# First attention: VectorE takes the products out of PSUM onto a running context, GpSimd only forms remainders

## The chip, the cores and the metric

The kernel runs on one core of a Trainium2 chip. The metric is the device time of one launch in microseconds (us). The engines named here are TensorE (PE in the profile; PEld is its loading of weights), VectorE (DVE), ScalarE (ACT), GpSimd (POOL) and the DMA queue of SyncE (SP). Each runs its own list of instructions in order and waits on semaphores for the others.

## The reference

Two graph-attention layers run on x of shape (8, 2048, 256), with residuals and normalizations. The change lies in the attention of the first layer, which has 4 heads of width 64 and takes a softmax of its own in each chunk of 256 keys; the chunks' results are added up:

```python
scores = jnp.einsum('bhnd,bhjcd->bhnjc', q, kc) / jnp.sqrt(jnp.asarray(Dh, dtype=q.dtype))
scores = jnp.clip(scores, -10.0, 10.0)
scores = jnp.where(mask == 0, jnp.asarray(-10.0, scores.dtype), scores)
attn = jax.nn.softmax(scores, axis=-1)          # over c, the 256 keys of a chunk
ctx = jnp.einsum('bhnjc,bhjcd->bhnd', attn, vc)  # summed over the chunks j
```

## The kernel before

The kernel is a row of stages, each a block in which all engines take part: projection, `attend_layer0`, `finish_layer0`, preparation of the second layer, second attention. The change touches `attend_layer0` alone.

The work of `attend_layer0` is cut into 1024 units. A unit is 512 queries (QG) of one head against one chunk of 256 keys. Eight units (NCH, the chunks) make a group, which is one output of 512 queries; four groups make a head (32 units); two heads make one pass of the loop (BODY_UNITS = 64 units); PAIR_COUNT = 16 passes make the stage. So there are 128 groups. The loops are written out unit by unit within a pass, and hardware loops run over the passes.

A unit goes through the engines thus:

- PE, `scores` (L596): four matmuls of 512 columns write the scores to `s_ps`, a ring of two.
- DVE, `mask` (L680): one scalar_tensor_tensor over 128x1024 elements reads `s_ps` and an int8 mask and writes the clipped scores to `probs`, a ring of eight (P_RING).
- ACT, `exponentials` (L647): the exponential, in place in `probs`.
- The float32 probabilities are cut for the matmul into their upper 16 bits, which PE reads in place, and a float16 remainder `rest`. Of 16 units, 8 have their remainder formed by DVE (L690), 5 by GpSimd (L724), and in 3, marked "PE" in SPLIT_BY, no remainder is formed and PE multiplies in float32.
- PE, `products`: 24 short matmuls (L623, L624, L626), or 8 in float32 (L616, 16 instructions in the trace), give for 4 tiles (QT) of 128 queries the 64 weighted sums and, as a 65th column, the sum of the probabilities, in `o_ps`, a ring of four (O_RING).
- ACT, `copy_sums` (L655): copies the 128x260 result out of PSUM into `sums`.
- For each group of eight units: DVE takes the reciprocal of the 32 sums (L695, `invert`); GpSimd multiplies the 2048 sums by it (L736, `scale`), and adds the eight chunks up in three steps (L747 twice, L753; `halve`), the last of which writes `context`, which SP stores to memory.

The order within an engine is written out by hand. PE gives the scores of unit u+5 (AHEAD) and then the products of unit u. DVE masks unit u+2 (MASK_AHEAD), then forms the remainder of unit u if it is one of its own, then takes a reciprocal where one is due. ACT takes the exponential of unit u+4, then the copy of unit u. GpSimd forms its remainders, and fits one of the four steps of the group before in behind them. What holds back what: `scores` of unit v waits until unit v-2 is masked (`masked`); `mask` of unit v waits for its scores and until the products of unit v-8 are done (`probs_free`); `products` of unit u wait for the remainder and until the result of unit u-4 has left PSUM (`sums_free`).

Of the kernel before, what the change touches and what calls it, by code (L numbers as in the profile page):

```python
# [6 lines left out]
ALU = mybir.AluOpType  # L7
# [13 lines left out]
H = 4  # L21
# [439 lines left out]
def attend_layer0(nc, c, s, B, N):  # L461
# [17 lines left out]
    AHEAD = 5  # L479
    EXP_AHEAD = 4  # L480
    MASK_AHEAD = 2
    assert BODY_UNITS % P_RING == 0 and NCH % O_RING == 0 and AHEAD < P_RING and PAIR_COUNT > 2
    with ExitStack() as ctx:
# [9 lines left out]
        sums = [sb(f"sums{i}", [P, NCH * QT, DV], F32) for i in range(2)]  # L493
        inverse = [sb(f"inverse{i}", [P, NCH * QT], F32) for i in range(2)]
        scaled = sb("scaled", [P, NCH * QT, DH], F32)
# [9 lines left out]
        rest_dve = sem("rest_dve")  # L505
        rest_pool = sem("rest_pool")
        probs_free = sem("probs_free")
        summed = sem("summed")
        sums_free = sem("sums_free")
        inverse_ready = sem("inverse_ready")  # L510
        group_free = sem("group_free")
        pool_step = sem("pool_step")
        context_ready = sem("context_ready")
# [3 lines left out]
        LEVELS = NCH.bit_length() - 1  # L517
        assert NCH == 1 << LEVELS and LEVELS >= 1

        def unit(u):  # L520
# [4 lines left out]
        SPLIT_BY = [("DVE", "Pool", "DVE", "Pool", "DVE", "PE", "Pool", "DVE",  # L525
                     "DVE", "Pool", "DVE", "Pool", "PE", "DVE", "PE", "DVE")[u % 16] for u in range(BODY_UNITS)]

        def rest_count(it, u):

            mine = [x == SPLIT_BY[u] for x in SPLIT_BY]  # L530
            ready = {"DVE": rest_dve, "Pool": rest_pool}[SPLIT_BY[u]]
            return ready, sum(mine) * it + sum(mine[:u + 1])

        @block.sync
        def _(sp):
# [47 lines left out]
        def _(pe):  # L583
# [16 lines left out]
            def products(it, u):  # L600
# [3 lines left out]
                in_float32 = SPLIT_BY[u] == "PE"  # L604
                if in_float32:
                    pe.wait_ge(probs_ready, BODY_UNITS * it + u + 1)
                else:
                    rest_ready, count = rest_count(it, u)
                    pe.wait_ge(rest_ready, count)
                pe.wait_ge(sums_free, BODY_UNITS * it + u + 1)  # L610
# [30 lines left out]
        @block.scalar  # L641
        def _(act):
            def exponentials(it, u):
                if u >= BODY_UNITS:
                    it, u = it + 1, u - BODY_UNITS
                act.wait_ge(masked, BODY_UNITS * it + u + 1)
                nc.scalar.activation(probs[u % P_RING][:], probs[u % P_RING][:], ACT.Exp, bias=c.exp_bias[:],  # L647
                                     scale=SCALE).then_inc(probs_ready, 1)

            def copy_sums(it, u):  # L650
                g = u // NCH
                if u % NCH == 0:
                    act.wait_ge(group_free, GROUPS * it + g + 1)
                act.wait_ge(probs_free, P_RING + BODY_UNITS * it + u + 1)
# [3 lines left out]
            act.sem_inc(sums_free, O_RING)  # L658
            for u in range(EXP_AHEAD):
                exponentials(0, u)  # L660
            with act.Fori(0, PAIR_COUNT - 1) as it:
                for u in range(BODY_UNITS):
                    exponentials(it, u + EXP_AHEAD)
                    copy_sums(it, u)
            for u in range(BODY_UNITS):
                if u + EXP_AHEAD < BODY_UNITS:
                    exponentials(PAIR_COUNT - 1, u + EXP_AHEAD)
                copy_sums(PAIR_COUNT - 1, u)

        @block.vector  # L670
        def _(dve):
            LATE = 2

# [11 lines left out]
            def take_rest(it, u):  # L685
                if SPLIT_BY[u] != "DVE":
                    return
                dve.wait_ge(probs_ready, BODY_UNITS * it + u + 1)
                p = probs[u % P_RING]
                nc.vector.tensor_tensor(rest[u % P_RING][:], p[:], p[:].bitcast(BF16)[:, :, 1::2], ALU.subtract  # L690
                                        ).then_inc(rest_dve, 1)

            def invert(it, g):
                dve.wait_ge(sums_free, O_RING + BODY_UNITS * it + NCH * (g + 1))
                nc.vector.reciprocal(inverse[g % 2][:], sums[g % 2][:, :, DH]).then_inc(inverse_ready, 1)  # L695

            def iteration(it, last):
                for u in range(BODY_UNITS):
                    if not (last and u + MASK_AHEAD >= BODY_UNITS):
                        mask(it, u + MASK_AHEAD)  # L700
                    take_rest(it, u)
                    g = u // NCH - 1
                    if u % NCH == LATE and g >= 0:
                        invert(it, g)
                    elif u % NCH == LATE and not (isinstance(it, int) and it == 0):
                        invert(it - 1, GROUPS - 1)
                if last:
                    invert(it, GROUPS - 1)

            for u in range(MASK_AHEAD):  # L710
                mask(0, u)
            iteration(0, last=False)
            with dve.Fori(1, PAIR_COUNT - 1) as it:
                iteration(it, last=False)
            iteration(PAIR_COUNT - 1, last=True)

        @block.gpsimd
        def _(pool):
            def take_rest(it, u):
                if SPLIT_BY[u] != "Pool":  # L720
                    return
                pool.wait_ge(probs_ready, BODY_UNITS * it + u + 1)
                p = probs[u % P_RING]
                nc.gpsimd.tensor_tensor(rest[u % P_RING][:], p[:], p[:].bitcast(BF16)[:, :, 1::2], ALU.subtract  # L724
                                        ).then_inc(rest_pool, 1)

            def group_steps(it, g):

                count = GROUPS * it + g
                i = g % 2  # L730

                def scale():
                    pool.wait_ge(inverse_ready, count + 1)
                    if not (isinstance(count, int) and count == 0):
                        pool.wait_ge(context_ready, count)
                    nc.gpsimd.tensor_tensor(scaled[:], sums[i][:, :, 0:DH],  # L736
                                            inverse[i][:].unsqueeze(2).to_broadcast([P, NCH * QT, DH]), ALU.mult
                                            ).then_inc(group_free, 1)

                def halve(level):  # L740
                    width = NCH * QT >> level + 1
                    if level == 0:
                        pool.wait_ge(group_free, 2 + count + 1)
                    else:
                        pool.wait_ge(pool_step, (LEVELS - 1) * count + level)
                    if level < LEVELS - 1:
                        nc.gpsimd.tensor_tensor(scaled[:, 0:width, :], scaled[:, 0:width, :],  # L747
                                                scaled[:, width:2 * width, :], ALU.add).then_inc(pool_step, 1)
                        return

                    if not (isinstance(it, int) and it == 0 and g < 2):
                        pool.wait_ge(context_stored[i], DMA * (NQ * it + g // 2))
                    nc.gpsimd.tensor_tensor(context[i][:], scaled[:, 0:QT, :], scaled[:, QT:2 * QT, :], ALU.add  # L753
                                            ).then_inc(context_ready, 1)

                return [scale] + [lambda level=level: halve(level) for level in range(LEVELS)]

            def iteration(it, last):
                for u in range(BODY_UNITS):
                    take_rest(it, u)  # L760

                    g, place = u // NCH - 1, u % NCH - FIRST_STEP
                    if place < 0 or place > LEVELS or (g < 0 and isinstance(it, int) and it == 0):
                        continue
                    (group_steps(it, g) if g >= 0 else group_steps(it - 1, GROUPS - 1))[place]()
# [1027 lines left out]
```

## Time and profile before

| | us |
|---|---|
| median of 3 runs (lowest to highest) | 4351.48 (4350.76 to 4356.44) |
| the profiled execution, own time | 4348.83 |
| its span, first to last instruction | 4347.0 |
| PE busy over the span | 3767.1 |
| DVE busy | 3749.3 |
| ACT busy | 2896.0 |
| POOL busy | 2239.6 |

The span is what the rows are measured in; the own time holds about 2 us more around it. A busy PE is not a PE at its peak, as matmuls overlap, so PE's pace is read from start to start of its rows. DVE's rows overlap a little too: an instruction's row begins before the row ahead of it has ended.

### The profile page before, as it was taken

The numbers are of one execution on the slowest core, as the hardware profiler recorded it, in microseconds if no ns is written. First come the engines' busy times: TensorE is split into PE (matmuls) and PEld (weight loads), VectorE is DVE, ScalarE is ACT, GpSimd is POOL, SyncE is SP. The second block draws the span as 40 slices with busy tenths as digits, with TensorE's granted clock in tenths as the row PEclk, the third lists the DMA queues.
The fourth block names the chain that finished last, engine by engine and source line by source line (L and its number), as shares of the span: only waits on it lengthen the run. The fifth ranks groups of instructions, "written<-read, shape, count | busy, mean of one in ns | idle before, by whom it ended". The sixth has DMA issues, their size and how long they took to land. (4 is left out here: it accounts for less than half of the span.)

```text
span 4347.0 us, 151027 instructions
## 1 busy us (share of the span) xinstructions
PE 3767.1 (87%) x64212; PEld 3006.6 (69%) x64212; DVE 3749.3 (86%) x4218; ACT 2896.0 (67%) x3417; POOL 2239.6 (52%) x1064
## 2 busy tenths in 40 slices
PE   7889788888888888888888887997798888988986
PEld 4555466666666666666666665786698888988886
DVE  5666799999999999999999997875789888988986
ACT  3333466666666666666666664776798798888885
POOL 1111499989999999989999896432000000000000
PEclk9999899999999999999999998998899999999998
DMA  6677321212212121121212212564312122122121
GB/s 214 224 232 229 103 58 35 58 33 58 49 43 59 33 58 44 48 58 35 58 38 54 58 35 75 204 205 161 100 49 87 43 85 81 49 82 87 53 68 61
DMA packets 297533, 369.66 MB, mean 85 GB/s; under 512 B 90992, under 2 KB 258032, under 8 KB 290800
## 3 DMA queue, kind: packets, MB, share of 16 engines
q1 hardware_dynamic: 296944, 360.31, 27.6%
q8 instruction: 552, 9.04, 0.9%
q14 instruction: 37, 0.30, 0.0%
HBM read 222.89 MB, written 137.36 MB: 83 GB/s over the span
## 5 line engine op out<-in xcount | busy, mean ns | idle before, releaser
L647 ACT ACTIVATE attend_probs<-attend_probs,const_exp_bias 128x1024 f32<-128x1024 f32 x1024 | 1180.1, 1152 | 607.8 <-DVE attend_probs L680 601.2
L680 DVE SCALAR_TENSOR_TENSOR attend_probs<-attend_s_ps,layer_clip_mask 128x1024 f32<-128x1024 f32 x1024 | 1209.5, 1207 | 113.5 <-PE attend_s_ps L596 111.9
L1468 PE MATMUL attend_acc<-attend_high,attend_positive 128*128 128x65 bf16 x8192 | 1077.1, 196 | 104.6 <-DVE attend_negative L1553 47.4
L1468 PE MATMUL attend_acc<-attend_low,attend_positive 128*128 128x65 f16 x8192 | 1076.8, 196 | 46.7 <-issue 46.4
L1468 PE MATMUL attend_acc<-attend_low,attend_negative 128*128 128x65 f16 x8192 | 1076.4, 196 | 7.8 <-issue 7.5
L1468 PE MATMUL attend_acc<-attend_high,attend_negative 128*128 128x65 bf16 x8192 | 1076.7, 196 | 6.2 <-issue 5.9
L1500 ACT ACTIVATE attend_sign<-attend_src_row,attend_factors 128x2048 int8<-128x2048 f32 x512 | 987.8, 1994 | 134.2 <-DVE attend_positive L1548 119.4
L596 PE MATMUL attend_s_ps<-attend_q_high,attend_k_split 128*128 128x512 f16 x2048 | 802.6, 392 | 270.7 <-DVE attend_probs L680 201.8
L690 DVE TENSOR_TENSOR attend_rest<-attend_probs 128x1024 f16<-128x1024 f32 x512 | 932.8, 1822 | 0.0
L1468 PEld LDWEIGHTS attend_acc<-attend_high,attend_positive 128*128 128x128 fp8e4 x8192 | 818.9, 100 | 113.4 <-issue 110.6
L1468 PEld LDWEIGHTS attend_acc<-attend_high,attend_negative 128*128 128x128 fp8e4 x8192 | 810.2, 99 | 49.6 <-issue 49.5
L1468 PEld LDWEIGHTS attend_acc<-attend_low,attend_negative 128*128 128x128 fp8e4 x8192 | 812.7, 99 | 8.0 <-issue 7.7
L1468 PEld LDWEIGHTS attend_acc<-attend_low,attend_positive 128*128 128x128 fp8e4 x8192 | 810.0, 99 | 6.0 <-issue 5.4
L596 PE MATMUL attend_s_ps<-attend_q_low,attend_k_split 128*128 128x512 f16 x2048 | 801.3, 391 | 0.0
L724 POOL TENSOR_TENSOR attend_rest<-attend_probs 128x1024 f16<-128x1024 f32 x320 | 711.6, 2235 | 137.2 <-ACT attend_probs L647 137.2
L623 PE MATMUL attend_o_ps<-attend_values,attend_probs 128*128 128x65 f16 x6656 | 719.1, 195 | 1.3 <-DVE attend_rest L690 1.3
L624 PE MATMUL attend_o_ps<-attend_values,attend_probs 128*128 128x64 f16 x6656 | 720.1, 197 | 0.0
L626 PE MATMUL attend_o_ps<-attend_values,attend_rest 128*128 128x65 f16 x6656 | 716.2, 194 | 0.0
L623 PEld LDWEIGHTS attend_o_ps<-attend_values,attend_probs 128*128 128x128 bf16 x6656 | 633.6, 99 | 104.4 <-issue 8.8
L624 PEld LDWEIGHTS attend_o_ps<-attend_values,attend_probs 128*128 128x128 bf16 x6656 | 631.1, 99 | 103.2 <-issue 9.8
L747 POOL TENSOR_TENSOR attend_scaled<-attend_scaled 128x1024 f32<-128x1024 f32 (+1 forms) x256 | 666.9, 2605 | 15.1
L1438 POOL TENSOR_TENSOR attend_var_eps<-attend_moments,const_eps 128x8 f32<-128x8 f32 x16 | 8.0, 503 | 1244.4 <-DVE attend_moments L1659 1244.4
(132 smaller groups left out, 6991.5 us busy)
## 6 DMA issues: line engine op xcount, KB each, us to landing
attend_src_row<-src_rows SPq DMA_DIRECT2D x32, 1024.0 KB, 4.9
v_ones<-finish_v SPq DMA_DIRECT2D x16, 1072.0 KB, 8.4
attend_value_rows<-v_ones SPq DMA_DIRECT2D x32, 536.0 KB, 3.5
v_split<-project_v_out SPq DMA_DIRECT2D x32, 520.0 KB, 3.1
v_whole<-project_v_sum SPq DMA_DIRECT2D x32, 520.0 KB, 5.0
attend_values<-v_split SPq DMA_DIRECT2D x32, 520.0 KB, 7.0
attend_whole<-v_whole SPq DMA_DIRECT2D x32, 520.0 KB, 8.9
project_x_in<-in_x SPq DMA_DIRECT2D x32, 512.0 KB, 6.0
```

The lines of the kernel that those rows point to most:

```text
L596: mm = nc.tensor.matmul(s_ps[u % S_RING][:, kt, :], k_split[hh][:, key:key + P], q[hh][:, g * QG:(g + 1) * QG], start=half == 0, stop=half ...
L623: nc.tensor.matmul(to[:, 0:DV], w_high, v[:, 0, :], start=kt == 0, stop=False)
L624: nc.tensor.matmul(to[:, 0:DH], w_high, v[:, 1, 0:DH], start=False, stop=False, skip_group_check=True)
L626: mm = nc.tensor.matmul(to[:, 0:DV], w_rest, v[:, 0, :], start=False, stop=last)
L647: nc.scalar.activation(probs[u % P_RING][:], probs[u % P_RING][:], ACT.Exp, bias=c.exp_bias[:], scale=SCALE).then_inc(probs_ready, 1)
L680: nc.vector.scalar_tensor_tensor(out=probs[u % P_RING][:], in0=s_ps[u % S_RING][:], scalar=-RAW_CLIP, in1=c.clip_mask[:, KT * j:KT * (j + ...
L690: nc.vector.tensor_tensor(rest[u % P_RING][:], p[:], p[:].bitcast(BF16)[:, :, 1::2], ALU.subtract).then_inc(rest_dve, 1)
L724: nc.gpsimd.tensor_tensor(rest[u % P_RING][:], p[:], p[:].bitcast(BF16)[:, :, 1::2], ALU.subtract).then_inc(rest_pool, 1)
L747: nc.gpsimd.tensor_tensor(scaled[:, 0:width, :], scaled[:, 0:width, :], scaled[:, width:2 * width, :], ALU.add).then_inc(pool_step, 1)
L1438: nc.gpsimd.tensor_tensor(var_eps[k][:], moments[k][:, :, 1], c.eps[:, 0:TH], ALU.add).then_inc(variance_ready, 1)
L1468: mm = nc.tensor.matmul(to[:, side * DV:(side + 1) * DV], matrices[side][:, j2, cols], part[:, side, j, :], start=first, stop=False, skip_ ...
L1500: nc.scalar.activation(sign[u % S_RING][:, j2, :], src_row[h % 2][:], ACT.Sign, bias=factors[h][:, MINUS_DST, j:j + 1], scale=-1.0).then_i ...
```

## The change

The whole group step leaves GpSimd, and the copy leaves ACT. DVE takes each unit's products out of PSUM itself: a reciprocal of the unit's four sums straight from `o_ps` (`invert`), and four instructions of 128x64, one for each tile of queries (`evict`), each of which multiplies the products in PSUM by the reciprocal, read as one scalar per partition, and adds them onto `context` (for the first chunk of a group it only multiplies). In exchange DVE forms no remainders. GpSimd forms all of them, 13 of each 16 units; PE still multiplies 3 of each 16 in float32. `sums`, `scaled` and their semaphores go.

The order changes with it. PE is now seven units ahead with the scores (AHEAD), DVE five with the mask (MASK_AHEAD). A step u of DVE is: `invert` of unit u-2 (EVICT_LAG), `mask` of unit u+5, `evict` of unit u-2. PE's wait for a free `o_ps` and SP's wait before the store both go by `evicted`, which DVE counts up.

```diff
-    AHEAD = 5
-    EXP_AHEAD = 4
-    MASK_AHEAD = 2
+    MASK_AHEAD = 5
+    EVICT_LAG = 2
+    AHEAD = MASK_AHEAD + S_RING
...
-        SPLIT_BY = [("DVE", "Pool", "DVE", "Pool", "DVE", "PE", "Pool", "DVE",
-                     "DVE", "Pool", "DVE", "Pool", "PE", "DVE", "PE", "DVE")[u % 16] for u in range(BODY_UNITS)]
+        BY_REST = [u % 16 not in (4, 9, 14) for u in range(BODY_UNITS)]
...
-                hold(sp, context_ready, NQ * (H * b + h) + g + 1, sp_held)
+                hold(sp, evicted, O_RING + NCH * (NQ * (H * b + h) + g + 1), sp_held)
...
-                pe.wait_ge(sums_free, BODY_UNITS * it + u + 1)
+                pe.wait_ge(evicted, BODY_UNITS * it + u + 1)
...
-                nc.scalar.copy(sums[g % 2][:, u % NCH * QT:(u % NCH + 1) * QT, :], o_ps[u % O_RING][:, :, 0:DV]
-                               ).then_inc(sums_free, 1)
...
+            def invert(it, u):
+                count = BODY_UNITS * it + u
+                dve.wait_ge(probs_free, P_RING + count + 1)
+                if not (isinstance(count, int) and count < 2):
+                    dve.wait_ge(evicted, O_RING + count - 1)
+                nc.vector.reciprocal(inverse[u % 2][:], o_ps[u % O_RING][:, :, DH]).then_inc(inverse_ready, 1)
+
+            def evict(it, u):
+                count = BODY_UNITS * it + u
+                group, j = u // NCH, u % NCH
+                i = group % 2
+                dve.wait_ge(inverse_ready, count + 1)
+                if j > 0:
+                    dve.wait_ge(evicted, O_RING + count)
+                elif not (isinstance(it, int) and it == 0 and group < 2):
+                    dve.wait_ge(context_stored[i], DMA * (NQ * it + group // 2))
+                for t in range(QT):
+                    part, factor = o_ps[u % O_RING][:, t, 0:DH], inverse[u % 2][:, t:t + 1]
+                    if j == 0:
+                        last = nc.vector.tensor_scalar(context[i][:, t, :], part, factor, None, ALU.mult)
+                    else:
+                        last = nc.vector.scalar_tensor_tensor(out=context[i][:, t, :], in0=part, scalar=factor,
+                                                              in1=context[i][:, t, :], op0=ALU.mult, op1=ALU.add)
+                last.then_inc(evicted, 1)
+
+            def step(it, u, first, last):
+                at = (it, u - EVICT_LAG) if u >= EVICT_LAG else (it - 1, u - EVICT_LAG + BODY_UNITS)
+                behind = u >= EVICT_LAG or not first
+                if behind:
+                    invert(*at)
+                if not (last and u + MASK_AHEAD >= BODY_UNITS):
+                    mask(it, u + MASK_AHEAD)
+                if behind:
+                    evict(*at)
...
+            with pool.Fori(0, PAIR_COUNT) as it:
                 for u in range(BODY_UNITS):
+                    if BY_REST[u]:
+                        pool.wait_ge(probs_ready, BODY_UNITS * it + u + 1)
+                        p = probs[u % P_RING]
+                        nc.gpsimd.tensor_tensor(rest[u % P_RING][:], p[:], p[:].bitcast(BF16)[:, :, 1::2],
+                                                ALU.subtract).then_inc(rest_ready, 1)
```

## Rows read from the trace of the kernel before

**Rows 1.** Windows: stretch, its us, engines' busy us (x instructions), PEclk, DMA.

```profile
479.00:2684.00 2205.00, 1940.93 (x27136) 1412.56 (x27136) 2098.16 (x1664) 1422.35 (x2048) 2009.45 (x832) 0.96 0.19 47
```

**Rows 2.** Groups of the stage: line, names, shapes, count | busy us, mean ns | idle before.

```profile
L680 DVE SCALAR_TENSOR_TENSOR attend_probs<-attend_s_ps,layer_clip_mask 128x1024 f32<-128x1024 f32 x1024 | 1209.5, 1207 | 113.5 <-PE attend_s_ps L596 111.9
L690 DVE TENSOR_TENSOR attend_rest<-attend_probs 128x1024 f16<-128x1024 f32 x512 | 932.8, 1822 | 0.0
L596 PE MATMUL attend_s_ps<-attend_q_high,attend_k_split 128*128 128x512 f16 x2048 | 802.6, 392 | 270.7 <-DVE attend_probs L680 201.8 <-issue 49.1 <-DMA attend_q_low<-q_split 19.7
```

**Rows 3.** Timeline of DVE and of GpSimd, where both read SBUF.

```profile
1552.12 4.03 DVE L690 TENSOR_TENSOR attend_rest<-attend_probs 128x1024 f16<-128x1024 f32 x1
...
1551.44 3.62 POOL L736 TENSOR_TENSOR attend_scaled<-attend_sums,attend_inverse 128x2048 f32<-128x2048 f32 x1
```

**Rows 4.** One line's view: duration in ns min/median/max, first and last start.

```profile
L690 DVE TENSOR_TENSOR attend_rest<-attend_probs x512: 1206/1336/4029, 485.3 to 2668.2; 128x1024 f16<-128x1024 f32 x171
L724 POOL TENSOR_TENSOR attend_rest<-attend_probs x320: 1884/1895/2909, 485.3 to 2660.7; 128x1024 f16<-128x1024 f32 x160
L680 DVE SCALAR_TENSOR_TENSOR attend_probs<-attend_s_ps,layer_clip_mask x1024: 1152/1211/1226, 481.1 to 2664.3; 128x1024 f32<-128x1024 f32 x171
```

**Rows 5.** Timeline of DVE, two instructions back to back: start, duration in us.

```profile
1543.86 1.21 DVE L680 SCALAR_TENSOR_TENSOR attend_probs<-attend_s_ps,layer_clip_mask 128x1024 f32<-128x1024 f32 x1
1545.00 1.21 DVE L690 TENSOR_TENSOR attend_rest<-attend_probs 128x1024 f16<-128x1024 f32 x1
```

**Rows 6.** Groups of DVE over the whole span, each shape by itself.

```profile
L444 DVE SCALAR_TENSOR_TENSOR project_split<-project_qk_ps,layer_bq,project_split 128x512 f16<-128x512 f32 x64 | 46.5, 744 | 44.3 <-ACT project_split L400 44.3
...
L695 DVE RECIPROCAL attend_inverse<-attend_sums 128x32 f32<-128x32 f32 x128 | 43.7, 341 | 1.4 <-ACT attend_sums L655 1.4
...
L1622 DVE RECIPROCAL attend_inverse<-attend_sums 128x16 f32<-128x16 f32 x32 | 7.9, 247 | 0.0
...
L1087 DVE SCALAR_TENSOR_TENSOR finish_bo_rows<-finish_bo_part,const_ident,finish_bo_rows 128x256 bf16<-128x256 bf16 x2 | 1.0, 484 | 0.1
...
L1079 DVE TENSOR_TENSOR finish_bo_rest<-const_bo,finish_bo_part 128x256 f32<-128x256 f32 x1 | 0.4, 426 | 0.0
```

**Rows 7.** Timeline of DVE in the second attention, short reads of PSUM.

```profile
3928.93 0.21 DVE L1606 TENSOR_TENSOR attend_sums<-attend_acc,attend_factors 128x65 f32<-128x65 f32 x1
3929.06 0.48 DVE L1613 TENSOR_TENSOR attend_sums<-attend_acc,attend_sums 128x195 f32<-128x195 f32 x2
```

**Rows 8.** Timeline of DVE and of GpSimd in the projection.

```profile
62.16 0.75 DVE L444 SCALAR_TENSOR_TENSOR project_split<-project_qk_ps,layer_bq,project_split 128x512 f16<-128x512 f32 x1 [1.75 <-ACT project_split L400]
...
61.57 2.08 POOL L325 TENSOR_TENSOR project_v_out<-project_v_sum,project_v_out 128x1024 f16<-128x1024 f32 x1 [12.79 <-ACT project_v_out L407]
```

**Rows 9.** Timeline of PE: the first matmul of each block, L623 to L626 being one.

```profile
1506.65 0.38 PE L596 MATMUL attend_s_ps<-attend_q_high,attend_k_split 128*128 128x512 f16 x1
...
1507.51 0.67 PE L616 MATMUL attend_o_ps<-attend_whole,attend_probs 128*128 128x65 f32 x5
...
1509.25 0.38 PE L596 MATMUL attend_s_ps<-attend_q_high,attend_k_split 128*128 128x512 f16 x1
...
1510.11 0.19 PE L623 MATMUL attend_o_ps<-attend_values,attend_probs 128*128 128x65 f16 x1
...
1510.84 0.38 PE L596 MATMUL attend_s_ps<-attend_q_high,attend_k_split 128*128 128x512 f16 x1
```

**Rows 10.** Timeline of PE at the end of a pass.

```profile
1584.19 0.60 PE L596 MATMUL attend_s_ps<-attend_q_high,attend_k_split 128*128 128x512 f16 x1 [3.52 <-issue]
...
1585.87 0.26 PE L623 MATMUL attend_o_ps<-attend_values,attend_probs 128*128 128x65 f16 x1
...
1587.19 0.62 PE L596 MATMUL attend_s_ps<-attend_q_high,attend_k_split 128*128 128x512 f16 x1
...
1589.88 0.38 PE L596 MATMUL attend_s_ps<-attend_q_high,attend_k_split 128*128 128x512 f16 x1
```

**Rows 11.** Timeline of DVE at the same place.

```profile
1586.11 1.23 DVE L680 SCALAR_TENSOR_TENSOR attend_probs<-attend_s_ps,layer_clip_mask 128x1024 f32<-128x1024 f32 x1 [3.16 <-PE attend_s_ps L596]
1589.12 1.23 DVE L680 SCALAR_TENSOR_TENSOR attend_probs<-attend_s_ps,layer_clip_mask 128x1024 f32<-128x1024 f32 x1 [1.79 <-PE attend_s_ps L596]
```

**Rows 12.** Windows at the same place, columns as in Rows 1.

```profile
1584.00:1587.00 3.00, 2.81 (x25) 1.72 (x26) 0.89 (x1) 0.00 (x0) 3.00 (x2) 0.50 0.03 5
```

**Rows 13.** Timeline of GpSimd, its last step of the stage.

```profile
2681.06 0.72 POOL L753 TENSOR_TENSOR attend_context<-attend_scaled 128x256 f32<-128x256 f32 x1
```

More of the change, by code:

```diff
@@ L516, in attend_layer0 @@
         block = ctx.enter_context(nc.Block())
-        LEVELS = NCH.bit_length() - 1
-        assert NCH == 1 << LEVELS and LEVELS >= 1
         def unit(u):
             return u // HEAD_UNITS, u % HEAD_UNITS // NCH, u % NCH
-        SPLIT_BY = [("DVE", "Pool", "DVE", "Pool", "DVE", "PE", "Pool", "DVE",
-                     "DVE", "Pool", "DVE", "Pool", "PE", "DVE", "PE", "DVE")[u % 16] for u in range(BODY_UNITS)]
+        BY_REST = [u % 16 not in (4, 9, 14) for u in range(BODY_UNITS)]
         def rest_count(it, u):
-            mine = [x == SPLIT_BY[u] for x in SPLIT_BY]
-            ready = {"DVE": rest_dve, "Pool": rest_pool}[SPLIT_BY[u]]
-            return ready, sum(mine) * it + sum(mine[:u + 1])
+            return sum(BY_REST) * it + sum(BY_REST[:u + 1])
         @block.sync
@@ L642, in _ @@
         def _(act):
[L643 to L654, printed above, removed]
-                nc.scalar.copy(sums[g % 2][:, u % NCH * QT:(u % NCH + 1) * QT, :], o_ps[u % O_RING][:, :, 0:DV]
-                               ).then_inc(sums_free, 1)
[L658 to L661, printed above, removed]
-                for u in range(BODY_UNITS):
[L663 to L668, printed above, removed]
+            with act.Fori(0, PAIR_COUNT) as it:
+                for u in range(BODY_UNITS):
+                    act.wait_ge(masked, BODY_UNITS * it + u + 1)
+                    nc.scalar.activation(probs[u % P_RING][:], probs[u % P_RING][:], ACT.Exp, bias=c.exp_bias[:],
+                                         scale=SCALE).then_inc(probs_ready, 1)
         @block.vector
         def _(dve):
-            LATE = 2
             def mask(it, u):
@@ L683, in mask @@
                     op0=ALU.max, op1=ALU.min).then_inc(masked, 1)
[L685 to L708, printed above, removed]
+            def invert(it, u):
[4 more added lines that the diff above has]
+                nc.vector.reciprocal(inverse[u % 2][:], o_ps[u % O_RING][:, :, DH]).then_inc(inverse_ready, 1)
@@ L711, in _ @@
                 mask(0, u)
-            iteration(0, last=False)
+            for u in range(BODY_UNITS):
+                step(0, u, first=True, last=False)
             with dve.Fori(1, PAIR_COUNT - 1) as it:
-                iteration(it, last=False)
-            iteration(PAIR_COUNT - 1, last=True)
+                for u in range(BODY_UNITS):
+                    step(it, u, first=False, last=False)
+            for u in range(BODY_UNITS):
+                step(PAIR_COUNT - 1, u, first=False, last=True)
@@ L717, in _ @@
+            for u in range(BODY_UNITS - EVICT_LAG, BODY_UNITS):
+                invert(PAIR_COUNT - 1, u)
+                evict(PAIR_COUNT - 1, u)
         @block.gpsimd
         def _(pool):
[L719 to L756, printed above, removed]
@@ L758, in iteration @@
-            def iteration(it, last):
-                for u in range(BODY_UNITS):
[L760 to L765, printed above, removed]
-                if last:
-                    for step in group_steps(it, GROUPS - 1):
-                        step()
```

26 lines of the change are left out of this document (7 added, 19 removed).

## The prediction

> **What bounds the kernel now.** I read the windows first, to see which engine is full in the stage that changes: between 479 and 2684 us DVE is busy 2098 of 2205 us, POOL 2009, PE 1941, ACT 1422 [rows 1]. Then the groups, to see what DVE spends it on [rows 2]: the masks cost their even 1.207 us, but the remainders 1.822 us on average, though the smallest of them is 1.206 [rows 4]. The timeline shows why: a remainder of 4.03 us starts at 1552.12, while a GpSimd step that began at 1551.44 runs for 3.62 us [rows 3]. Both read two tensors from SBUF, and one holds up the other; GpSimd's own remainders are 1.895 us at the median and 2.909 at worst [rows 4]. A mask, which reads one tensor from PSUM and one from SBUF, never exceeds 1.226 us among 1024 of them, beside a GpSimd that is nearly always busy [rows 4]. So the stage is bound by DVE, made longer by GpSimd, and by a second thing, at each end of a pass: PE sits idle 3.52 us with no releaser ("issue") [rows 10], and DVE loses 3.16 + 1.79 us behind it [rows 11]. The 49.1 us of "issue" [rows 2] are 14 such places (49.1/3.52).
>
> The stretch to compare runs from the first mask, 481.1 [rows 4], to the end of GpSimd's last step, 2681.06 + 0.72 = 2681.8 [rows 13]: 2200.7 us. Check: masks 1024 x 1.135 = 1162 (start to start [rows 5], so 0.075 of each 1.21 lies under the next instruction), remainders 512 x (1.822 - 0.075) = 895, reciprocals 128 x 0.26 = 34, together 2091; the rest is idle time [rows 2] and about 9 us of GpSimd tail.
>
> **The change, part by part.**
>
> *DVE's step.* Removed: 895 us of remainders and 34 of reciprocals. Added, 1024 times: one reciprocal of four elements and four instructions of 128x64.
> - Reciprocal: 341 ns for 32 elements and 247 for 16 [rows 6], so 5.9 ns an element and 176 ns for four; less the 0.075 that overlaps, 0.10 us.
> - One `evict` instruction: no row has this form at this size. The lower bound is a 65-column read of PSUM and SBUF without a scalar per partition: 3929.06 - 3928.93 = 0.13 us start to start [rows 7]. A scalar per partition costs 58 ns more: 484 ns against 426 for 256 elements [rows 6]. That gives 0.19. The only PSUM row with such a scalar says nearly the same: 744 ns for 512 columns [rows 6]; 448 columns fewer at 1.04 ns ((1207 - 210)/(1024 - 65), from the mask [rows 2] and the 65-column row [rows 7]) leave 278, less 0.075 = 0.20. I take 0.19, the row of the right size plus the measured surcharge; ends 0.13 and 0.25 (rivals).
> - The step: 1.135 + 0.10 + 4 x 0.19 = 1.995 us, times 1024 = 2043 us. The waits in it cost nothing in themselves: the reciprocal that `evict` needs is one mask old, and a running mask hides DVE's register work, as now.
>
> *PE behind it.* Scores take 0.86 us, short products 0.73, float32 products 1.74 [rows 9]; the mean is 0.86 + (13 x 0.73 + 3 x 1.74)/16 = 1.78 us a unit, below 1.995. But the new order closes a loop: in step u the mask frees `s_ps`, PE then gives scores u+7 and products u, and DVE wants these products two steps later, before its next mask; behind `invert` wait that mask, ACT and PE. From the mask's start: 1.21 for it, 0.05 hand-over, 0.86, 1.74 + 0.16 to the end of the last matmul, 0.04: 4.06 for a float32 unit, about 3.05 for another. DVE comes for them after 2 x 1.995 - 0.10 = 3.89. So 192 float32 units stall 0.16 us each: 31 us; the others have 0.8 to spare. (0.04 for a hand-over is an estimate: the mask of rows 11 starts 0.24 after PE went over to products at 1585.87 [rows 10], and a score matmul ends about 0.20 after the next block starts.)
>
> *The end of a pass.* PE's jump stays: its list is as long as before. After the last products PE is away for 3.52 us, then runs two units slowly: scores 1.68 and products 1.32, then 2.69 for the next [rows 10]; the granted clock is 0.50 there [rows 12], the lower of its two levels (1.2 GHz). From the mask of the pass's last step: last product matmul at 2.8, end 3.0, scores again at 6.5, first products 9.6; DVE wanted them at 3 x 1.995 - 0.10 = 5.9: 3.7 us lost, and 0.8 with the second slow unit. 14 times 4.5 = 63 us, about what is lost there today (4.95 [rows 11]). DVE's own list grows from 104 instructions a pass (64 masks, 32 remainders, 8 reciprocals) to 384 (6 for each unit), with waits and register work on top of both, so its jump may become long like PE's; bounds 0 and 3.5 us. It would begin while PE is away and DVE waits anyhow, so I put it at nothing; without that cover it costs 13 x 3.5 = 45 us. The Trainium skill (Runtime: NRT & Kernel Launch, Instruction fetch mechanics) says that most engines hold 512 instructions and PE 2048 in a buffer filled in order, which speaks for the long jump; no run here shows it on DVE.
>
> *GpSimd.* Removed: all group steps. Added: 512 remainders. 13 of 16 units x 1.895 = 24.6 us against 16 x 1.995 = 31.9: 77% busy. A remainder is ready about 4.5 us after its mask and wanted five steps, 10 us, after it, so it is hidden; the cover is gone only if one takes above 2.4 us on average.
>
> *ACT and SP.* ACT loses the copies and keeps 1.152 us a unit, hidden. SP's stores come earlier; `context` is wanted again two groups later, 16 steps, so that wait is hidden.
>
> *Tail.* After the last products today: copy, reciprocal, four GpSimd steps, some 9 us. After: one reciprocal and four short instructions, 0.9 us, inside the 2043.
>
> **Sum.** 2043 + 31 + 63 + 3 for the start and end = 2140 against 2200.7: 60 us less. The profiled execution took 4348.8, 2.7 under the median 4351.5; so 4288 in its terms and 4291 as a median.
>
> **Rivals.**
> 1. *The scalar is free at this size* (0.13 each, [rows 7]). The step is 1.76, PE's pace decides more: 1799 + 192 x 0.64 + 14 x 5.5 + 3 = 2002, time 4152. Against it: two rows with such a scalar, 256 and 512 columns, both show it inside the duration.
> 2. *Slower: DVE's short instructions are dear.* Place: the four `evict`s; price 0.25 each. Step 2.23, 2284 + 14 x 3.6 + 3 = 2337, time 4488. The point from which it decides is 0.214 each, 24 ns above what I take: step 2.09, sum 2200 (the shrinking stalls give back a third). For it: no row has the form and four per unit magnify every error, 4 us per ns. Against it: rows 7 show 0.13 for a read of PSUM of the same length. The Trainium skill (VectorE: DVE Perf Modes, The TRN2 errata) gives a PSUM-to-SBUF instruction of VectorE 120 cycles plus one per element at 0.96 GHz, which would be 0.19 us for 64 columns without a scalar; by that, as an estimate, this rival comes true; rows 7, at 0.13, contradict it.
> 3. *Slower: `evict` fights GpSimd as the remainders did*, because it reads `context` and a scalar in SBUF. If each unit paid what a remainder pays now, 1.822 - 1.207 = 0.61 us, 1024 x 0.61 = 630 us more: about 4920. Against it: L444 has just these operands and ran inside a GpSimd instruction of two SBUF tensors (62.16 within 61.57 to 63.65) in 0.75 us, its usual time [rows 6, 8].
> 4. *It doesn't do what it says:* DVE is freed of 929 us and loaded with 881 (1024 x 0.86), so the gain comes mostly from masks that stand still less. If idle time comes back elsewhere (DVE's long jump uncovered, `evict` at 0.205), it ends within 10 us of today: 4350.
>
> **How the numbers follow.** Forecast 4291, chance 0.64; its own range is 4255 to 4335 (`evict` at 0.175 to 0.207). Rival 1: 0.10. Rival 2: 0.14. Rival 3: 0.04. Rival 4: 0.08. The range that should hold 8 in 10 takes the forecast, rival 4, and the near parts of 1 and 2: 4170 to 4410. About 0.2% (9 us) is what a measurement of this kernel can tell from no change. Faster 0.73 (forecast and rival 1, less a little at the edge), same 0.08, slower 0.19.
>
> **What would show it.** In the profile after: `evict` rows that start 0.19 apart; masks 1.21 as now; GpSimd's remainders all at 1.9; DVE busy near 2.0 us a unit with short idle times, ended by PE's float32 products, and some 4 us at the end of a pass; a stage of about 2140 us. Wrong would be: starts 0.21 apart or more, DVE waiting on its own reciprocal, GpSimd rows near 2.9, or DVE idle with no releaser at each pass.

## The result and the profile after

| | us |
|---|---|
| median after, 4 runs (lowest to highest) | 4276.56 (4275.48 to 4278.22) |
| median before, 4 runs | 4351.18 (4350.76 to 4356.44) |
| ratio after to before, 95% interval | 0.9826 (0.9809 to 0.9843) |
| span of the profiled execution after | 4273.7 |
| forecast | 4291 (4170 to 4410), faster at 0.73 |

The kernel became 74.6 us faster, 1.7%. The forecast was 60 us.

The stage after, in windows with the columns of [rows 1], and the groups of DVE and POOL in it:

```profile
479.00:2684.00 2205.00, 2026.48 (x27481) 1461.07 (x27482) 2104.74 (x6298) 1214.61 (x1100) 1610.85 (x865) 0.98 0.21 54
479.00:2610.00 2131.00, 1962.47 (x27136) 1408.39 (x27136) 2043.94 (x6148) 1176.90 (x1024) 1576.65 (x836) 0.99 0.20 49
```

```profile
L706 POOL TENSOR_TENSOR attend_rest<-attend_probs 128x1024 f16<-128x1024 f32 x832 | 1576.1, 1895 | 560.0 <-ACT attend_probs L634 524.7
L645 DVE SCALAR_TENSOR_TENSOR attend_probs<-attend_s_ps,layer_clip_mask 128x1024 f32<-128x1024 f32 x1024 | 1226.7, 1198 | 22.1 <-PE attend_s_ps L585 21.7
...
L671 DVE SCALAR_TENSOR_TENSOR attend_context<-attend_o_ps,attend_inverse,attend_context 128x64 f32<-128x64 f32 x3584 | 762.1, 275 | 0.3
...
L655 DVE RECIPROCAL attend_inverse<-attend_o_ps 128x4 f32<-128x4 f32 x1024 | 178.6, 174 | 79.2 <-PE attend_o_ps L614 38.3 <-issue 17.8 <-PE attend_o_ps L604 0.4
L669 DVE TENSOR_SCALAR attend_context<-attend_o_ps,attend_inverse 128x64 f32<-128x64 f32 x512 | 108.8, 275 | 0.0
```

The second window is cut at the new end of the stage, 74 us before that of [rows 1]. DVE is still the full engine (2044 of 2131). Its idle time, before the change almost all in front of masks [rows 2], now stands in front of the reciprocal (L655), which waits for products: by the idle columns 114.9 us before (113.5 and the 1.4 of rows 6), 101.6 after. Most of the gain is thus in how long DVE's instructions take. GpSimd's remainders take 1895 ns on average; before, their worst was 2909 [rows 4]. The view of that line shows how even they have become:

```profile
L706 POOL TENSOR_TENSOR attend_rest<-attend_probs x832: 1891/1895/1897, 485.9 to 2599.6; 128x1024 f16<-128x1024 f32 x167
```

DVE's timeline in the middle of a pass (start, duration, merged instructions):

```profile
1537.68 0.85 DVE L669 TENSOR_SCALAR attend_context<-attend_o_ps,attend_inverse 128x64 f32<-128x64 f32 x4
1538.65 0.18 DVE L655 RECIPROCAL attend_inverse<-attend_o_ps 128x4 f32<-128x4 f32 x1
...
1541.96 0.85 DVE L671 SCALAR_TENSOR_TENSOR attend_context<-attend_o_ps,attend_inverse,attend_context 128x64 f32<-128x64 f32 x4
1542.73 0.17 DVE L655 RECIPROCAL attend_inverse<-attend_o_ps 128x4 f32<-128x4 f32 x1
1542.82 1.19 DVE L645 SCALAR_TENSOR_TENSOR attend_probs<-attend_s_ps,layer_clip_mask 128x1024 f32<-128x1024 f32 x1
1543.93 0.85 DVE L671 SCALAR_TENSOR_TENSOR attend_context<-attend_o_ps,attend_inverse,attend_context 128x64 f32<-128x64 f32 x4
```

A step reads off directly: four instructions of `evict` from 1541.96 to 1542.73 (0.77, so 0.192 each), the reciprocal to 1542.82 (0.09), the mask to 1543.93 (1.11): 1.97 us. At 1537.68 the same four are followed by a reciprocal only 0.97 later instead of 0.77: that is a stall of 0.20 behind a float32 unit, too short to be listed as a wait.

At the end of a pass (DVE's reciprocals and one mask, then PE's first scores after its pause; in each fence the first end of a pass, then one of the 13 others; rows between are left out):

```profile
615.46 0.18 DVE L655 RECIPROCAL attend_inverse<-attend_o_ps 128x4 f32<-128x4 f32 x1
...
625.70 0.18 DVE L655 RECIPROCAL attend_inverse<-attend_o_ps 128x4 f32<-128x4 f32 x1 [3.82 <-PE attend_o_ps L614]
...
628.57 0.18 DVE L655 RECIPROCAL attend_inverse<-attend_o_ps 128x4 f32<-128x4 f32 x1 [0.69 <-PE attend_o_ps L614]
...
1546.66 0.17 DVE L655 RECIPROCAL attend_inverse<-attend_o_ps 128x4 f32<-128x4 f32 x1
...
1550.15 0.18 DVE L655 RECIPROCAL attend_inverse<-attend_o_ps 128x4 f32<-128x4 f32 x1 [1.44 <-issue]
1550.34 1.23 DVE L645 SCALAR_TENSOR_TENSOR attend_probs<-attend_s_ps,layer_clip_mask 128x1024 f32<-128x1024 f32 x1
...
1556.84 0.18 DVE L655 RECIPROCAL attend_inverse<-attend_o_ps 128x4 f32<-128x4 f32 x1 [2.54 <-PE attend_o_ps L614]
...
1558.93 0.17 DVE L655 RECIPROCAL attend_inverse<-attend_o_ps 128x4 f32<-128x4 f32 x1
```

```profile
622.39 0.60 PE L585 MATMUL attend_s_ps<-attend_q_high,attend_k_split 128*128 128x512 f16 x1 [3.18 <-issue]
...
1553.56 0.61 PE L585 MATMUL attend_s_ps<-attend_q_high,attend_k_split 128*128 128x512 f16 x1 [3.15 <-DVE attend_probs L645]
```

DVE's idle time there is 4.51 us once and 3.97 us on average 13 times (3.98 in the place shown), against 4.95 before [rows 11]. "issue" means that the engine waited for nothing that the profile shows; at the end of a pass, where its list jumps back, this is read as a wait for the list itself. An idle column leaves out that the rows right behind a stall follow each other more slowly. Counted from start to start, four steps take 615.46 to 628.57 = 13.11 us at the first end and 1546.66 to 1558.93 = 12.27 at the other. Less 4 x 1.97 and the 0.21 that the float32 unit among them costs anyway, 5.0 and 4.2 us are lost; by this count the 14 ends lose 59 us, 4.2 each.

The stage by itself, from the first mask at 483.4 to the end of the last `evict` at 2606.15, is 2122.7 us; before it was 2200.7:

```profile
L645 DVE SCALAR_TENSOR_TENSOR attend_probs<-attend_s_ps,layer_clip_mask x1024: 1190/1194/1226, 483.4 to 2597.1; 128x1024 f32<-128x1024 f32 x171
...
2605.29 0.86 DVE L671 SCALAR_TENSOR_TENSOR attend_context<-attend_o_ps,attend_inverse,attend_context 128x64 f32<-128x64 f32 x4
```

### The profile page after: what moved, and what is told of

Read it like the earlier page. It is cut to its first block and busy times, and to the rows that moved or that the text cites. A ratio compares the mean times of both kernels' runs of the same rounds, so it can differ in the third digit from the quotient of the medians.

```text
span 4273.7 us, 156424 instructions
## 1 busy us (share of the span) xinstructions
PE 3793.9 (89%) x64212; PEld 3006.6 (70%) x64212; DVE 3694.3 (86%) x8698; ACT 2650.6 (62%) x2393; POOL 1804.2 (42%) x1064
## 5 line engine op out<-in xcount | busy, mean ns | idle before, releaser
L706 POOL TENSOR_TENSOR attend_rest<-attend_probs 128x1024 f16<-128x1024 f32 x832 | 1576.1, 1895 | 560.0 <-ACT attend_probs L634 524.7
L645 DVE SCALAR_TENSOR_TENSOR attend_probs<-attend_s_ps,layer_clip_mask 128x1024 f32<-128x1024 f32 x1024 | 1226.7, 1198 | 22.1 <-PE attend_s_ps L585 21.7
L585 PE MATMUL attend_s_ps<-attend_q_high,attend_k_split 128*128 128x512 f16 x2048 | 790.9, 386 | 180.0 <-DVE attend_probs L645 147.8
L585 PE MATMUL attend_s_ps<-attend_q_low,attend_k_split 128*128 128x512 f16 x2048 | 784.1, 383 | 0.0
L671 DVE SCALAR_TENSOR_TENSOR attend_context<-attend_o_ps,attend_inverse,attend_context 128x64 f32<-128x64 f32 x3584 | 762.1, 275 | 0.3
L612 PE MATMUL attend_o_ps<-attend_values,attend_probs 128*128 128x64 f16 x6656 | 706.2, 196 | 0.0
L611 PE MATMUL attend_o_ps<-attend_values,attend_probs 128*128 128x65 f16 x6656 | 704.6, 193 | 0.0
L614 PE MATMUL attend_o_ps<-attend_values,attend_rest 128*128 128x65 f16 x6656 | 702.2, 192 | 0.0
L611 PEld LDWEIGHTS attend_o_ps<-attend_values,attend_probs 128*128 128x128 bf16 x6656 | 625.9, 97 | 99.9 <-issue 3.3
L612 PEld LDWEIGHTS attend_o_ps<-attend_values,attend_probs 128*128 128x128 bf16 x6656 | 622.4, 98 | 99.8 <-issue 3.9
L614 PEld LDWEIGHTS attend_o_ps<-attend_values,attend_rest 128*128 128x128 f16 x6656 | 624.0, 100 | 0.0
```

What stands on the lines that cost most here:

```text
L585: mm = nc.tensor.matmul(s_ps[u % S_RING][:, kt, :], k_split[hh][:, key:key + P], q[hh][:, g * QG:(g + 1) * QG], start=half == 0, stop=half ...
L611: nc.tensor.matmul(to[:, 0:DV], w_high, v[:, 0, :], start=kt == 0, stop=False)
L612: nc.tensor.matmul(to[:, 0:DH], w_high, v[:, 1, 0:DH], start=False, stop=False, skip_group_check=True)
L614: mm = nc.tensor.matmul(to[:, 0:DV], w_rest, v[:, 0, :], start=False, stop=last)
L645: nc.vector.scalar_tensor_tensor(out=probs[u % P_RING][:], in0=s_ps[u % S_RING][:], scalar=-RAW_CLIP, in1=c.clip_mask[:, KT * j:KT * (j + ...
L671: last = nc.vector.scalar_tensor_tensor(out=context[i][:, t, :], in0=part, scalar=factor, in1=context[i][:, t, :], op0=ALU.mult, op1=ALU.add)
```

## The experiments

All times stand beside the changed kernel's 4276.6 and the kernel before, which ran beside them at 4350.6 (first four) and 4351.6 (last three). e2, e3 and e5 leave a part of the output out, and their times are of one execution each; the others are medians of four.

**e1_lag3: VectorE comes for the products one step later.**

```diff
-    EVICT_LAG = 2
+    EVICT_LAG = 3
```

> The changed kernel with EVICT_LAG 3 instead of 2, so that VectorE comes for a unit's products one step (1.97 us) later. The theory of the loop (mask frees the scores' buffer, TensorE gives scores and products, VectorE wants them back two steps later): the stalls behind the 192 float32 units (0.21 us each, 41 us) go altogether, and the 14 stalls at the ends of the passes (about 4.0 us each) shrink by up to 1.97 to about 2.0, 28 us; together 68 us less than the changed kernel's 4276.6, so about 4208. If VectorE's idle time had another cause (the remainders on GpSimd, its own long list of instructions), the time stays near 4277.

Measured: 4208.9 us (4207.1 to 4214.0), ratio to before 0.9679 (0.9663 to 0.9695). The view of the reciprocal's line holds no wait for PE any more, only the wait for its own list at 13 ends of passes. The masks, though, now wait for scores 24 times instead of 2 (second fence: the view of waits of this run, then of the changed kernel):

```profile
L655 DVE RECIPROCAL attend_inverse<-attend_o_ps x1024: 159/168/183, 493.4 to 2538.1; 128x4 f32<-128x4 f32 x171
its engine sat idle before it (us, times) until:
  issue: 18.1, 13
```

```profile
DVE attend_probs L645 <- PE attend_s_ps L585: 37.2, 24, 20.9
...
DVE attend_probs L645 <- PE attend_s_ps L585: 21.7, 2, 21.3
```

One wait of some 21 us in each view lies before the first mask of the stage. So the stalls behind products were the loop mask - scores - products - VectorE: with one step more in it the 40 us behind float32 units are gone, as forecast. The ends of passes shrank less than forecast: 18.1 and 16.3 us of idle time are left there, 2.5 for each instead of the 2.0 expected. The time still came out 68 us lower; some 6 us of that are not traced.

**e2_immediate: the scalar per partition by itself.**

```diff
-                    part, factor = o_ps[u % O_RING][:, t, 0:DH], inverse[u % 2][:, t:t + 1]
+                    part, factor = o_ps[u % O_RING][:, t, 0:DH], 0.5
```

> The changed kernel with a constant 0.5 in place of the reciprocal read as one scalar per partition (the normalization by the sums is left out; the reciprocal itself is still formed). If the scalar per partition costs 58 ns in each of the four instructions, they start 0.13 us apart instead of 0.19; VectorE's step falls from 1.97 to 1.73 us, the stalls behind float32 products grow from 0.21 to about 0.70 us and those at the ends of the passes from 4.0 to about 5.2, and the time is 1024 x 1.73 + 192 x 0.70 + 14 x 5.2 = 1980 against 2123 now: about 4130. If the 0.19 is the price of any short read of PSUM by VectorE, the starts stay 0.19 apart and the time stays at 4277.

Measured: 4114.4 us, 162 less than the changed kernel. DVE's timeline:

```profile
1502.55 0.60 DVE L671 SCALAR_TENSOR_TENSOR attend_context<-attend_o_ps,attend_context 128x64 f32<-128x64 f32 x4
1503.77 0.18 DVE L655 RECIPROCAL attend_inverse<-attend_o_ps 128x4 f32<-128x4 f32 x1 [0.61 <-PE attend_o_ps L604]
...
1504.99 0.60 DVE L671 SCALAR_TENSOR_TENSOR attend_context<-attend_o_ps,attend_context 128x64 f32<-128x64 f32 x4
1505.51 0.17 DVE L655 RECIPROCAL attend_inverse<-attend_o_ps 128x4 f32<-128x4 f32 x1
```

Four take 0.52 us (1504.99 to 1505.51) instead of 0.77, 0.13 each: the scalar costs 0.06 us an instruction. Of the 4096 x 0.06 = 246 us saved in work, only 162 arrive, because VectorE now comes too early by more: the reciprocal of 1503.77 starts 1.22 us after the first `evict` row instead of 0.52, a stall of 0.70 behind a float32 unit (L604), as forecast. In the view of waits these are 120.7 us over 185 times:

```profile
DVE attend_inverse L655 <- PE attend_o_ps L604: 120.7, 185, 1.6
```

**e3_sbuf_evict: the same instructions with both tensors in SBUF.**

```diff
-                    part, factor = o_ps[u % O_RING][:, t, 0:DH], inverse[u % 2][:, t:t + 1]
+                    part, factor = stand_in[:, t, :], inverse[u % 2][:, t:t + 1]
```

> The changed kernel with the four instructions reading a constant tile of SBUF in place of the products in PSUM (the products are left out of the output). They then read two tensors from SBUF, as the remainders of VectorE before the change did. If two SBUF tensors are what holds up VectorE and GpSimd against each other, an instruction that meets a GpSimd remainder (on for 74% of the time) lasts up to 1.9 us, a unit loses some 0.6 us or more, and the time is about 4900 (4500 to 5300), with GpSimd's rows lengthened too. If PSUM has no part in it, the rows stay at 0.275 us and the time at 4277.

(The tile is filled with ones once, in front of the loops; not shown.) Measured: 5265.7 us, at the upper end of the range. DVE and GpSimd at one place, then their groups:

```profile
1508.56 3.55 DVE L673 SCALAR_TENSOR_TENSOR attend_context<-attend_stand_in,attend_inverse,attend_context 128x64 f32<-128x64 f32 x4
...
1513.23 0.86 DVE L673 SCALAR_TENSOR_TENSOR attend_context<-attend_stand_in,attend_inverse,attend_context 128x64 f32<-128x64 f32 x4
```

```profile
1507.91 3.92 POOL L710 TENSOR_TENSOR attend_rest<-attend_probs 128x1024 f16<-128x1024 f32 x2 [2.94 <-ACT attend_probs L636]
```

```profile
L673 DVE SCALAR_TENSOR_TENSOR attend_context<-attend_stand_in,attend_inverse,attend_context 128x64 f32<-128x64 f32 x3584 | 1658.5, 520 | 0.6 <-DVE attend_inverse L657 0.4
L710 POOL TENSOR_TENSOR attend_rest<-attend_probs 128x1024 f16<-128x1024 f32 x832 | 1582.0, 1905 | 1541.8 <-ACT attend_probs L636 1528.8
```

The four short instructions take 3.55 us while two remainders run on GpSimd, until 1511.83, and 0.86 where none runs. GpSimd is hardly held up (1.905 us on average): the long instruction makes the short ones wait. These rows are busy for 1658.5 us instead of 762.1, which is 896 of the 989 us lost; the rest goes with longer waits for products (162 us in front of the reciprocal instead of 39). So rival 3 is a real mechanism. What spares the changed kernel from it is that one of the two tensors lies in PSUM, as nothing else in the instruction differs; the scalar from SBUF does not bring it on. The Trainium skill (SBUF — State Buffer, SBUF: two separate sides) says that VectorE and GpSimd share one pair of ports, which a VectorE instruction with two SBUF inputs needs when the GpSimd instruction reads SBUF too, and which whoever starts first keeps for its whole instruction. The trace agrees: the four end at 1512.11, just behind the second remainder. The expectation that GpSimd's rows would lengthen too was wrong here.

**e4_all_rest: no products in float32.**

```diff
-        BY_REST = [u % 16 not in (4, 9, 14) for u in range(BODY_UNITS)]
+        BY_REST = [True for u in range(BODY_UNITS)]
```

> The changed kernel with a remainder for every unit, so that no products are made in float32. The loop theory: the 41 us of stalls behind float32 products go and nothing replaces them, as GpSimd's 1.895 us a unit still fits under VectorE's 1.97: about 4236. If GpSimd becomes the bound (each 0.05 us of pause between two of its instructions makes 1.945), the time is between 4240 and 4290; and above 4290 its queue, 96% full, throws VectorE back after each end of a pass.

Measured: 4212.5 us (4205.1 to 4216.4), ratio 0.9687 (0.9671 to 0.9703): 64 us gained, 23 more than forecast. GpSimd, now busy for 1937 of the stage's 2064 us (94%), did not become the bound. The stalls behind float32 units are gone, and those at the ends of passes shrank too, which was not foreseen: what is left of the reciprocal's waits is

```profile
DVE attend_inverse L655 <- PE attend_o_ps L614: 40.8, 34, 3.4
```

2.9 us of idle time for each of 14 ends, against 4.0. In the changed kernel a float32 unit is the last but one of each pass (62 = 14 modulo 16), so PE goes into its pause later there; that this is the cause of the 23 us was not tried.

**e5_no_group: the kernel before without GpSimd's group steps.**

```diff
-                    nc.gpsimd.tensor_tensor(scaled[:], sums[i][:, :, 0:DH],
-                                            inverse[i][:].unsqueeze(2).to_broadcast([P, NCH * QT, DH]), ALU.mult
+                    nc.gpsimd.tensor_tensor(scaled[:, 0:1, 0:1], sums[i][:, 0:1, 0:1],
+                                            inverse[i][:, 0:1].unsqueeze(2), ALU.mult
...
-                        nc.gpsimd.tensor_tensor(scaled[:, 0:width, :], scaled[:, 0:width, :],
-                                                scaled[:, width:2 * width, :], ALU.add).then_inc(pool_step, 1)
+                        nc.gpsimd.tensor_tensor(scaled[:, 0:1, 0:1], scaled[:, 0:1, 0:1],
+                                                scaled[:, 0:1, 0:1], ALU.add).then_inc(pool_step, 1)
...
-                    nc.gpsimd.tensor_tensor(context[i][:], scaled[:, 0:QT, :], scaled[:, QT:2 * QT, :], ALU.add
+                    nc.gpsimd.tensor_tensor(context[i][:, 0:1, 0:1], scaled[:, 0:1, 0:1], scaled[:, 0:1, 0:1], ALU.add
```

> The kernel before with the group steps of GpSimd cut to one element each (the scaling and the sums over the chunks are left out of the output; their waits and their order stay). If before the change VectorE lost its time to GpSimd (two SBUF tensors on both sides), its remainders fall from 1.82 us to about 1.4 on average, since only the 320 remainders of GpSimd are left to meet: 315 us of excess shrink with GpSimd's busy time, 2009 to about 610, to some 95, and the time falls by about 250 to 4100 (4040 to 4160), below the changed kernel's. If the remainders are slow for a reason of their own, only the GpSimd tail of 9 us goes: about 4342.

(`context` is set to zero once in front of the stage; not shown.) Measured: 4144.1 us, 207 less than before and 132 less than the changed kernel. The remainders and the masks:

```profile
L691 DVE TENSOR_TENSOR attend_rest<-attend_probs 128x1024 f16<-128x1024 f32 x512 | 767.7, 1499 | 0.4 <-ACT attend_probs L648 0.4
L725 POOL TENSOR_TENSOR attend_rest<-attend_probs 128x1024 f16<-128x1024 f32 x320 | 716.8, 2240 | 1160.5 <-ACT attend_probs L648 1160.5
L681 DVE SCALAR_TENSOR_TENSOR attend_probs<-attend_s_ps,layer_clip_mask 128x1024 f32<-128x1024 f32 x1024 | 1208.5, 1208 | 76.8 <-PE attend_s_ps L597 73.7
```

DVE's fall from 1822 to 1499 ns on average, 165 us of the 207; most of the rest is in the masks, whose waits for scores fall from 111.9 [rows 2] to 73.7 us. The excess over 1207 that is left, 512 x 0.29 = 150 us, is above the 95 forecast: GpSimd's own remainders alone still meet DVE's, and are lengthened by them (2240 ns on average, where the shortest before was 1884 [rows 4]). So of the 315 us that DVE's remainders were held up before, somewhat over half came from the group steps and the rest from GpSimd's remainders. Without being held up, forming remainders on DVE is cheaper than what replaced it: 512 x 1.13 = 579 us against 1024 x (0.77 + 0.09) = 881. The change wins because both ways of being held up end, and not because the new work is smaller.

**e6_lag3_all_rest: e1 and e4 together.**

> The changed kernel with EVICT_LAG 3 and a remainder for every unit. Both edits alone gave about 4210 by taking away the same 40 us of stalls behind float32 products, so by the theory of the loop the two together don't add up: what is left of VectorE's idle time is the end of each pass, 2.3 to 2.8 us, and the time is 4195 to 4210. If the two edits took away different stalls they would add up to about 4143. If GpSimd, 96% full, now sets the pace, above 4215.

Measured: 4194.0 us (4190.3 to 4198.0), ratio 0.9645 (0.9624 to 0.9665). Alone the edits gave 68 and 64 us, together 83, not 132: for the larger part they take away the same stalls.

**e7_wide: two long instructions in place of four short ones.**

```diff
-    EVICT_LAG = 2
+    EVICT_LAG = 3
...
+            def multiply(it, u):
+                count = BODY_UNITS * it + u
+                dve.wait_ge(inverse_ready, count + 1)
+                part = o_ps[u % O_RING][:, :, 0:DH]
+                nc.vector.tensor_tensor(part, part, inverse[u % 2][:].unsqueeze(2).to_broadcast([P, QT, DH]), ALU.mult
+                                        ).then_inc(multiplied, 1)
...
+                if j == 0:
+                    last = nc.vector.tensor_copy(context[i][:], part)
+                else:
+                    last = nc.vector.tensor_tensor(context[i][:], part, context[i][:], ALU.add)
...
+                    add(*back(it, u, EVICT_LAG + 1))
...
+                    multiply(*back(it, u, EVICT_LAG))
```

> The changed kernel with the four instructions of 128x64 replaced by two of 128x256: one multiplies the products in PSUM, in place, by the reciprocals spread over 64 columns, and one step later another adds them from PSUM onto the context; the reciprocal and the product come three steps behind. Neither reads two SBUF tensors nor one scalar per partition. By the durations of the runs, 256 columns are 0.267 us of stream and 0.065 between starts: VectorE's step falls from 1.97 to 1.111 + 0.09 + 2 x 0.332 = 1.865 us, 107 us less than with EVICT_LAG 3 alone (4209), with some more waiting on TensorE, whose mean is 1.78: 4105 to 4130. If writing PSUM from VectorE is dearer by 0.1 us, or GpSimd is met after all, above 4200.

Measured: 4112.5 us (4109.8 to 4118.3), ratio 0.9452 (0.9433 to 0.9471): 164 us below the changed kernel and 96 below e1_lag3, which has the same lag (forecast 107). It is the fastest here that computes everything. Its groups, and one step of its timeline:

```profile
L662 DVE TENSOR_TENSOR attend_o_ps<-attend_o_ps,attend_inverse 128x256 f32<-128x256 f32 x1024 | 433.1, 423 | 0.0
L678 DVE TENSOR_TENSOR attend_context<-attend_o_ps,attend_context 128x256 f32<-128x256 f32 x896 | 372.0, 415 | 0.0
```

```profile
1540.51 0.41 DVE L678 TENSOR_TENSOR attend_context<-attend_o_ps,attend_context 128x256 f32<-128x256 f32 x1
1540.84 0.42 DVE L662 TENSOR_TENSOR attend_o_ps<-attend_o_ps,attend_inverse 128x256 f32<-128x256 f32 x1
1541.17 0.17 DVE L656 RECIPROCAL attend_inverse<-attend_o_ps 128x4 f32<-128x4 f32 x1
```

From start to start each is 0.33 us, together 0.66 against 0.77. The one that writes to PSUM takes no longer than the one that writes to SBUF, and neither is lengthened by GpSimd: the means, 423 and 415 ns, are those of the rows shown.

## Why the prediction was right, and where its terms were off

- *What bounds the kernel.* Shown: with the group steps cut (e5), DVE's remainders fall by 0.32 us each and the time by 207 us; with two SBUF tensors in `evict` (e3) VectorE is held up again, at 989 us. The deeper look-ahead of masks and scores, a part of the same change, was not tried by itself; what the whole change takes off DVE's idle time is 13 us.
- *DVE's step.* Forecast 1.995 us, measured 1.97. The `evict` was 0.19 and is 0.192; the surcharge for the scalar, read from rows of another size, holds (e2: 0.06). The reciprocal was 0.10 and is 0.09. The mask was taken at 1.135 as before and is 1.11, worth 25 us, which the prediction did not foresee; the cause is open (below). 1024 x 1.97 = 2017, against 2043.
- *Stalls behind float32 products.* Forecast 0.16 us, measured 0.20 (timeline above): the mechanism is right, shown by e1 and e4, and the size follows the shorter step, as 2 x 1.97 - 0.09 = 3.85 is 0.21 ahead of 4.06. 192 x 0.2 is about 40 us instead of 31.
- *The ends of passes.* Forecast 4.5 us, counted from start to start; by that count 5.0 the first time and 4.2 in the one shown later, 59 us for all 14 instead of 63. The second slow unit, counted at 0.8, costs 0.9 and 1.0 us at the first two ends and nothing of that size at the other twelve: in the place shown, PE runs only one unit slowly before the granted clock is back (windows; the columns as above):

```profile
1553.00:1556.00 3.00, 2.44 (x18) 1.34 (x19) 1.30 (x5) 1.15 (x1) 2.93 (x2) 0.52 0.23 48
1556.00:1559.00 3.00, 3.00 (x46) 2.06 (x44) 2.16 (x7) 0.72 (x1) 0.69 (x1) 0.91 0.75 170
```

- *DVE's own jump* was put at nothing because PE is away meanwhile, with 0 to 3.5 us as its bounds. It has become a long one: 1.44 us of idle "issue" appears at 1550.15, and 17.8 us over 13 times in all, where before there was none. The prediction had named such idle time as a sign of being wrong; the sign came, but the term holds, as it costs nothing. The first end of a pass, where DVE's list does not jump yet, loses 5.0 us, the others no more. PE is away for 3.18 us at that first end and for 3.23 on average at the 13 others. In the row at 1553.56 the profile names a mask as what PE waited for, but the one that these scores need, which started at 1550.34 and ran 1.23, had ended 2.0 us earlier. The Trainium skill's account of the instruction buffer (Runtime: NRT & Kernel Launch, Instruction fetch mechanics), cited in the prediction, says that a jump to a place outside of what the buffer holds waits until that is fetched. The new idle time agrees; the size of the buffer is not shown.
- *GpSimd and ACT* are hidden as forecast: GpSimd is busy 1576 of 2131 us with rows of 1895 ns, and e4 shows that even 94% does not bind.
- *Sum.* 2017 + 40 + 59 and, as in the forecast, 3 for the start and end: 2119 of the 2122.7 measured; forecast 2140. The error of 17 us is DVE's step (26, nearly all of it the mask) and the ends of passes (4), against the stalls (9) and 4 that are unaccounted. That the stalls took back a third of what the mask gave is no chance: a shorter step comes earlier for the products.
- *Rivals.* Rival 1 (scalar free): refuted by the 0.192 and by e2, which is what it would have looked like, at 4114. Rival 2 (dear short instructions): refuted, 0.192 is below its 0.214. For the form without a scalar, the formula of the Trainium skill (VectorE: DVE Perf Modes, The TRN2 errata) that it named gives 0.19 us, as an estimate. The measurement contradicts it: e2 has 0.13. Rival 3: its mechanism is real (e3), but the form in the kernel does not meet it. Rival 4: the premise holds, what was added is nearly as much as what was removed (881 against 929). Its remark that the gain would come mostly from masks that stand still less does not fit the prediction's own sum, in which 929 - 881 = 48 of the 60 us are busy time. So it came: DVE's work went from 2091 to 2017, 74 of the 78 us by which the stage became shorter, 25 of them the mask. The idle time did come back, in front of the reciprocal, but only to the amount that the sum had put there.

## What to carry to other kernels

A gain from moving work between engines can lie in ending a contention rather than in the work moved: count for each instruction how many tensors it reads from SBUF beside a GpSimd that does the same, and read the spread of its durations (1206 to 4029 here), not the mean alone. When many short instructions replace few long ones, price them start to start from rows of the same size and add what their operands cost; a scalar per partition was 0.06 us each time, and two long instructions without it were 96 us cheaper here (e7 against e1). Then draw the loop that the new order closes: one more step of lag was worth nearly as much as the change itself (68 against 75 us).

## What the runs showed of the hardware that was not expected

- A mask starts its successor 1.11 us later here and in all runs with the new order, 1.135 before, with the same operands. In each of these runs it stands 0.09 us behind a short reciprocal. Where the reciprocal came late and the mask starts some 0.2 behind it, the old value is back (1.14 in the changed kernel, from the mask at 1550.34 to the next row at 1551.48). And in the kernel before, two masks behind a reciprocal take 2.20 us instead of 2 x 1.135:

```profile
1518.05 0.34 DVE L695 RECIPROCAL attend_inverse<-attend_sums 128x32 f32<-128x32 f32 x1
1518.32 2.29 DVE L680 SCALAR_TENSOR_TENSOR attend_probs<-attend_s_ps,layer_clip_mask 128x1024 f32<-128x1024 f32 x2
1520.52 2.66 DVE L690 TENSOR_TENSOR attend_rest<-attend_probs 128x1024 f16<-128x1024 f32 x1
```

  So the short masks go with the reciprocal in front; that it is the cause was not tried.
- Where a long GpSimd instruction and short VectorE ones with two SBUF tensors meet, the loss is one-sided: GpSimd's rows went from 1.895 to 1.905 us on average, VectorE's from 0.275 to 0.520 (e3).
